# First stage of a gated attention kernel: one norm pass, router logits beside the values, expert weights on another queue

## What was changed

The second pass of sums is dropped. The second variance is worked out from the first one on small tiles, and GpSimd multiplies `xn` by it to give `xn2`. For batch 0 ScalarE applies the first norm, for the other three VectorE does. `gate_w` times gamma stands beside the value columns of `wqkv_sb`, so that one product gives values and raw logits; the router scales them and adds the part of beta. The turns and copies of `xn2` and the separate logit products go. GpSimd fills each value tile after a power instead of all at the end. On SyncE's queue the first round's maxima are served before the bias rows, features and values of group 2; a round's maxima are loaded by two transfers instead of four; the expert weights are loaded by GpSimd's queue after the router has given its slots. The router starts at slot -8 instead of in front of the slots.

```diff
-        A_BANKS, V_BANK, LOGIT_BANK = 5, 5, 7
+        A_BANKS, V_BANK = 5, 5
+        V_TILES = ((0, 1, 2), (3, 4, 5), (6, 7))
+        VC = D + E
...
-            a_pieces += [("x", b, c) for c in range(2)] + [("norm2", b - 1, c) for c in range(2) if b > 0]
             a_pieces += [(what, b, c) for c in range(2) for what in ("q", "k")]
-            a_pieces += [("norm2", b, c) for c in range(2) if b == B - 1]
-            a_pieces += [("v", b, c) for c in range(2)] + [("logits", n, 0) for n in (b - 1, b) if 0 <= n < b or n == B - 1]
-        a_fills = [piece for piece in a_pieces if piece[0] not in ("v", "logits")]
+            if b + 1 < B:
+                a_pieces += [("x", b + 1, c) for c in range(2)]
+            a_pieces += [("v", b, c) for c in range(len(V_TILES))]
+        a_fills = [piece for piece in a_pieces if piece[0] != "v"]
...
-        norms_before = {("x", 0): (0, 1), ("q", 0): (2,), ("q", 1): (3,)}
...
+        LATE_LOADS = 12
+        ROUTE_FROM = -8
+        ROUTE_EXP_AT = 0
...
-            for dst, src in ((bv_bc[:], bqkv[2 * D:3 * D].partition_broadcast(P)), (gate_sb[:], gate_w),
+            for dst, src in ((bv_bc[:], bqkv[2 * D:3 * D].partition_broadcast(P)),
...
-            load_bias_rows(slice(2, 4), rows_in)
-            load_features(0, 2)
-            load_values(0, 2)
...
-                    for v in (AFTER, BEFORE):
-                        sp.dma_start(qf[row:row + 3, hg, :, v, qh * HALF:(qh + 1) * HALF],
-                                     max_dram[qh, half]).then_inc(max_in[(2 * hg + qh) % 4], 16)
+                    sp.dma_start(qf[row:row + 3, hg, :, :, qh * HALF:(qh + 1) * HALF],
+                                 max_dram[qh, half].unsqueeze(2).broadcast_to([3, 2, 2, HALF])
+                                 ).then_inc(max_in[(2 * hg + qh) % 4], 16)
...
             load_maxima(0, 0, 0)
-            sp.dma_start(w1_sb[:].rearrange("p (e h) -> p e h", e=E),
-                         w1.rearrange("e d h -> d e h")).then_inc(weights_in, 16)
-            sp.dma_start(w2_sb[:].rearrange("p (m d) -> p m d", d=D),
-                         w2.rearrange("e (c p) d -> p (e c) d", p=P)).then_inc(weights_in, 16)
+            load_bias_rows(slice(2, 4), rows_in)
+            load_features(0, 2)
+            load_values(0, 2)
...
-            for n in range(2 * B - 2):
+                nc.gpsimd.tensor_tensor(rstd[:, n], rstd[:, n], power[:, 0:KT], ALU.pow).then_inc(rstd_ready, 1)
+
+            for n in range(B):
                 power_of(n)
-            fill_values()
+                if 0 < n <= VT:
+                    fill_values(n - 1)
             for b in range(B):
                 for s, split in ((0, q_split), (1, k_split)):
                     pool.wait_ge(mid_ready, 2 * b + 1 + s)
                     nc.gpsimd.tensor_tensor(parts[b][s][:, 2], qk32[:, b % 2, s], parts[b][s][:, 1],
                                             ALU.subtract).then_inc(split, 1)
-                if 2 * B - 2 + b < 2 * B:
-                    power_of(2 * B - 2 + b)
-                pool.wait_ge(v_read, 2 * b + 2)
+                pool.wait_ge(v_read, len(V_TILES) * (b + 1))
                 pool.dma_start(v_dram[b * HG * P:(b + 1) * HG * P].rearrange("(g p) c -> p g c", p=P),
                                v_tiles[b % VT].rearrange("p (g c) -> p g c", g=HG)).then_inc(v_stored[b % VT], 16)
-            pool.wait_ge(logit_ps, B)
+            pool.wait_ge(var2_step, 3)
+            rstd2 = rstd[:, B:].rearrange("p b t -> p (b t)")
+            nc.gpsimd.tensor_tensor(rstd2, rstd2, power[:], ALU.pow).then_inc(rstd2_ready, 1)
+            pool.wait_ge(rstd2_ready, 1)
+            for b in range(B):
+                pool.wait_ge(xn_ready[b], 1)
+                nc.gpsimd.tensor_tensor(xn2_3[:, b * KT:(b + 1) * KT], xn3[:, b * KT:(b + 1) * KT],
+                                        rstd[:, B + b].unsqueeze(2).broadcast_to(wide), ALU.mult).then_inc(norm2_ready, 1)
...
+            for b in range(B):
+                pool.wait_ge(proj_stored[b], 16 * STORES)
+            pool.dma_start(w1_sb[:].rearrange("p (e h) -> p e h", e=E),
+                           w1.rearrange("e d h -> d e h")).then_inc(weights_in, 16)
+            pool.dma_start(w2_sb[:].rearrange("p (m d) -> p m d", d=D),
+                           w2.rearrange("e (c p) d -> p (e c) d", p=P)).then_inc(weights_in, 16)
...
-                             (bias_rows[rows + 4:rows + 5], beta.unsqueeze(0)), (wqkv_sb[:], Wqkv)):
+                             (bias_rows[rows + 4:rows + 5], beta.unsqueeze(0)), (wqkv_sb[:, 0:3 * D], Wqkv), (gate_sb[:], gate_w)):
...
+                dve.wait_ge(rstd_ready, B)
+                second = rstd[:, B:]
+                nc.vector.tensor_tensor(second, moments[:, 0:B, :, 1], rstd[:, 0:B], ALU.mult).then_inc(var2_step, 1)
+                dve.wait_ge(var2_step, 1)
+                nc.vector.tensor_tensor(second, second, rstd[:, 0:B], ALU.mult).then_inc(var2_step, 1)
+                dve.wait_ge(var2_step, 2)
+                nc.vector.tensor_scalar(second, second, EPS, None, ALU.add).then_inc(var2_step, 1)
...
+                dve.wait_ge(v_ps, len(V_TILES) * b + c + 1)
+                bias = bv_bc[:].rearrange("p (g h c) -> p g h c", g=HG, c=HD)
+                for n, k in enumerate(tiles):
+                    dst = v_sb[b % VT][:, :, k, 0:GH * VW].rearrange("p g (h c) -> p g h c", c=VW)[:, :, :, 0:HD]
+                    src = ps[:, V_BANK + c, n * VC:n * VC + D].rearrange("p (g h c) -> p g h c", g=HG, c=HD)
+                    nc.vector.tensor_tensor(dst, src, bias, ALU.add)
+                if b == 0 and c == len(V_TILES) - 1:
+                    nc.vector.tensor_copy(beta_gate[:], ps[:, V_BANK + c, len(tiles) * VC:len(tiles) * VC + E])
+                at = (b * KT + tiles[0]) * E
+                nc.vector.tensor_copy(logits[:, at:at + len(tiles) * E].rearrange("p (t e) -> p t e", e=E),
+                                      ps[:, V_BANK + c, 0:len(tiles) * VC].rearrange("p (t e) -> p t e", e=VC)[:, :, D:]
+                                      ).then_inc(v_read, 1)
...
-            late = (2 * B - 2, 2 * B - 1)
-            for i in range(2 * B - 2):
-                norm_sums(i)
-                if 0 < i <= B:
-                    norm_shift(i - 1)
-                elif i > B:
-                    norm_apply(i - 1)
-                if i == 1:
-                    dve.wait_ge(bias_turned, 1)
...
-            norm_apply(2 * B - 3)
...
+            norm_sums(2)
+            norm_apply(1)
+            norm_sums(3)
+            norm_apply(2)
+            norm_apply(3)
             for b in range(B):
                 split(b)
-                if 2 * B - 3 + b in late:
-                    norm_apply(2 * B - 3 + b)
-                for half in range(2):
-                    values(b, half)
-                if 2 * B - 2 + b in late:
-                    norm_sums(2 * B - 2 + b)
+                if b == 0:
+                    dve.wait_ge(late_in, 16 * LATE_LOADS)
+                for c in range(len(V_TILES)):
+                    values(b, c)
+                if b == 0:
+                    second_variance()
...
-                dve.wait_ge(logit_ps, B)
-                yield from link(v.tensor_copy(logits, ps[:, LOGIT_BANK, 0:T * E]))
+                dve.wait_ge(v_read, len(V_TILES) * B)
+                dve.wait_ge(rstd2_ready, 1)
+                dve.wait_ge(v_stored[2], 16)
+                rstd2 = rstd[:, B:].rearrange("p b t -> p (b t)")
+                yield from link(tt(by_e(logits), by_e(logits), over_e(rstd2), ALU.mult))
+                beta_part = beta_gate[:].unsqueeze(1).broadcast_to([P, T, E])
+                yield from link(tt(by_e(logits), by_e(logits), beta_part, ALU.add))
                 yield from link(reduce(small[0], by_e(logits), AX.X, ALU.max))
                 tt(by_e(logits), by_e(logits), over_e(small[0]), ALU.subtract).then_inc(shifted, 1)
-                for _ in range(ROUTE_EXP_AT + 4):
+                for _ in range(ROUTE_EXP_AT + 3 - (ROUTE_FROM + 3)):
                     yield
                 dve.wait_ge(route_exp, 1)
...
-                    if i == 0 and 0 < slot < BATCH_SLOTS:
+                    if i == 0 and ROUTE_FROM <= slot < BATCH_SLOTS:
...
-                    pe.wait_ge(a_read, a_place["norm2", b, 1] + 1)
-                    for j in range(KT):
-                        at = (b * KT + j) * E
-                        i = mm(ps[:, LOGIT_BANK, at:at + E], xn2T[b % 2][:, j * P:(j + 1) * P], gate_sb[:], start=True, stop=True)
-                    i.then_inc(logit_ps, 1)
...
+                    for n, k in enumerate(tiles):
+                        i = mm(ps[:, V_BANK + c, n * VC:(n + 1) * VC], xnT[b % 2][:, k * P:(k + 1) * P], wqkv_sb[:, 2 * D:],
+                               start=True, stop=True)
+                    if b == 0 and c == len(V_TILES) - 1:
+                        at = len(tiles) * VC
```

(132 more changed lines are left out.)

## What the kernel has to compute

```python
xn = layernorm(x)                                  # eps 1e-5
qkv = xn @ Wqkv + bqkv                             # 16 heads of 8
s = softmax(q @ k.T / sqrt(8) - slope_h * |i - j|) @ v   # per head, over 1024 keys
s = s @ Wout + bout
xn2 = (xn - mean(xn)) / sqrt(var(xn) + 1e-5)       # the norm of the second branch
xg  = xn2 * gamma + beta
p = softmax(xg @ gate_w)                           # 8 experts, the best 2, weights made to sum to 1
f = sum over the 2 chosen e of w_e * (gelu(xg @ w1[e] + b1[e]) @ w2[e] + b2[e])
out = x + s * silu(f + xn)
```

## Baseline

| what | before |
|---|---|
| median of 3 runs | 968.5 us (968.16 to 968.79) |
| the profiled execution: its time / its span | 970.14 us / 968.3 us |
| PE busy | 900.4 us (93%) |
| DVE busy | 806.1 us (83%) |
| ACT busy | 703.5 us (73%) |
| POOL busy | 240.0 us (25%) |
| chain that ended last | PE 70%, DVE 17%, DMA 5%, ACT 3%, SPq 2%, issue 2% |

### Profiler output for the unedited kernel

The page is one execution under the profiler, slowest core; times in us unless marked ns, Lnnn a source line. Parts: engine busy times, 40 slices in busy tenths (PEclk is TensorE's granted clock), DMA queues, the critical chain, the costliest instruction groups (busy, mean ns, idle before and its releaser), DMA issues.

```text
span 968.3 us, 28671 instructions
## 1 busy us (share of the span) xinstructions
PE 900.4 (93%) x11418; PEld 524.1 (54%) x11419; DVE 806.1 (83%) x1225; ACT 703.5 (73%) x1468; POOL 240.0 (25%) x258
## 2 busy tenths in 40 slices
PE   3879599999899999999999999989999999999996
PEld 2663244454444445454444444479999954454453
DVE  7989499999799999999999999954444479999774
ACT  6740288787688888888888888865555588887874
POOL 4760000000377600000000000012222247778400
PEclk9785599999999999999999999999999999999999
DMA  9699750303542430303113030312222123111051
GB/s 195 207 296 326 174 124 4 62 4 85 198 115 63 103 58 8 62 5 63 35 32 62 3 63 4 72 42 66 65 65 65 60 59 77 37 47 40 11 133 44
DMA packets 56369, 78.26 MB, mean 81 GB/s; under 512 B 9857, under 2 KB 34982, under 8 KB 56150
## 3 DMA queue, kind: packets, MB, share of 16 engines
q1 hardware_dynamic: 47608, 54.74, 24.5%
q0 software_dynamic: 8304, 21.64, 6.8%
q10 hardware_dynamic: 346, 0.28, 0.1%
HBM read 44.12 MB, written 32.51 MB: 79 GB/s over the span
## 4 chain that ended last, share of the span: by engine, by line
PE 70%; DVE 17%; DMA 5%; ACT 3%; SPq 2%; issue 2%; POOL 0%; DVEq 0%; ACTq 0%
PE ps L1177 24%; PE ps L1129 16%; PE ps L1107 9%; DVE row_max L904 8%; PE ps L1265 7%; PE ps L1274 7%; PE ps L1092 4%; DVE xn L746 2%; ACT work L660 2%; DMA max_dram<-max_rows 2%; PE ps L1153 2%; DVE stats L732 1%; DMA qf<-max_dram 1%; DMA k_dram<-attn 1%; SPq L451 1%
## 5 line engine op out<-in xcount | busy, mean ns | idle before, releaser
L660 ACT ACTIVATE work<-ps 128x512 f32<-128x512 f32 x1024 | 555.7, 597 | 138.1 <-PE ps L1092 87.9
L904 DVE TENSOR_REDUCE row_max<-ps 128x1 f32<-128x1024 f32 x512 | 614.0, 1221 | 47.8 <-PE ps L1092 34.7
L1129 PE MATMUL ps<-qf,kf 63*128 63x512 bf16 (+4 forms) x1536 | 337.5, 310 | 16.8 <-DMA qf<-max_dram 15.8
L1107 PE MATMUL ps<-kf,qf 60*128 60x512 bf16 (+4 forms) x1536 | 343.7, 320 | 5.9 <-DVE row_max L904 5.2
L1177 PE MATMUL ps<-work,vg 128*32 128x256 f32 x4096 | 328.6, 393 | 5.7 <-issue 3.6
L1129 PEld LDWEIGHTS ps<-qf,kf 63*128 63x128 bf16 x1536 | 92.8, 94 | 220.7 <-ACT work L660 170.5
L1092 PE MATMUL ps<-ahead_sb,diag 64*128 64x64 f16 x2560 | 193.6, 191 | 0.0
L1092 PEld LDWEIGHTS ps<-ahead_sb,diag 64*128 64x128 f16 x2560 | 160.1, 96 | 46.9 <-issue 3.6
L578 POOL DMA_DIRECT2D slot_y<-slot_out x71 | 38.3, 540 | 408.8 <-DVE slot_out L1013 408.6
L1107 PEld LDWEIGHTS ps<-kf,qf 60*128 60x128 bf16 x1536 | 106.3, 95 | 42.2 <-DVE row_max L904 20.4
L705 ACT ACTIVATE work<-ps,bias_cols 128x128 f32<-128x128 f32 x284 | 81.1, 368 | 63.9 <-PE ps L1265 63.8
(11 more groups left out here) (148 smaller groups left out, 528.4 us busy)
## 6 DMA issues: line engine op xcount, KB each, us to landing
qf<-q_dram SPq DMA_DIRECT2D x64, 192.0 KB, 5.4
kf<-k_dram SPq DMA_DIRECT2D x32, 192.0 KB, 6.2
slot_x<-picked POOLq DMA_DIRECT2D x1, 4608.0 KB, 14.9
slot_in<-slot_x SPq DMA_DIRECT2D x71, 64.0 KB, 1.8
slot_y<-slot_out POOLq DMA_DIRECT2D x71, 64.0 KB, 1.8
xn<-in_L_attn_x SPq DMA_DIRECT2D x8, 512.0 KB, 6.2
vg<-v_dram SPq DMA_DIRECT2D x16, 236.0 KB, 6.8
v_dram<-work POOLq DMA_DIRECT2D x3, 944.0 KB, 8.6
```

The costliest lines, as they stand in the source:

```text
L660: nc.scalar.activation(probs[:, slot % 2, h], ps[:, t % T_BANKS, :], ACT.Exp).then_inc(exp_done, 1)
L904: reduce(row_max[:, r % 2, h, qt % QT:qt % QT + 1], ps[:, pair(u):pair(u) + 2, :].rearrange("p b q -> p (b q)"), AX.X, ALU.max).then_inc(s ...
L1107: i = mm(bank[:, a - first:z - first], q[:, BEFORE if past else AFTER, :], kf[rows, hg, h // 2, a:z], start=n == 0, stop=n == len(parts_of ...
L1129: i = mm(bank[:, a - first:z - first], keys, qf[rows, hg, h // 2, AFTER if past else BEFORE, a:z], start=n == 0, stop=n == len(parts_of) - ...
```

## On the chip

Change in run time: -2.8%.

The changed kernel takes 942.31 us (median of 4 runs, 939.04 to 945.88) against 968.33 us (967.64 to 968.79): ratio 0.9722, 95% interval 0.9700 to 0.9744, or 26 us less. The forecast was 950 us with a range of 943 to 958. The profiled execution took 940.8 us, its span 939.1 us.

What follows compares the result with a forecast made beforehand. Slot 0 was bounded by the later of VectorE's chain (92 us) and the stores with first maxima (93 us), moving 19.5 us from 112.5; less 1 us for GpSimd and router, 968.5 - 18.5 = 950 us, range 943 to 958.

Steps and rivals of the forecast that it cites:

- the main mechanism: Up to slot 0: two chains side by side; slot 0 moves from 112.5 to about 93 us, reaching the end.
- how much earlier the stores would end: Stores of q and k before slot 0: nearly full DMA, so only about 5 us earlier, 87 instead of 91.8 us.
- The second chain: VectorE's first stage and units: units start near 60 us instead of 70.8, 26 take 32 us, slot 0 near 92 us.
- the price of eight norm applications: VectorE's first stage: eight-tile applications at 4.2 to 6.5 us each, falling from four to three.
- The passes of sums: Second norm on VectorE: four passes go, each about 1.56 us for sums and 0.8 for the rest, together about 9.5 us.
- The order of the queue: Last store of k to slot 0: maxima ahead of group 2's loads, store 2 us, issuing 2.5, load 2.
- a full queue in front of the second round's maxima: Group 2's loads delay second-round maxima; if this and GpSimd's multiplications give back 23 us, it ends at 972; slower 0.04.
- attention is paced by the slots: After slot 0: the change hardly touches the slots, so the first stage's gain should reach the end.
- the 1 us taken off for GpSimd's multiplication and the router's steps: Beside the units: GpSimd's multiplication of xn2 and the router's steps now run there, costing 1 us of the gain.

## Looking back

### Why the prediction was wrong

The direction and the main mechanism were right, the size was not: 18.5 us were forecast and 26.0 us measured. The measured cause is that slot 0, the first slot of attention, starts at 85.9 us instead of 112.6, 26.7 us earlier, with almost the same distance to the end behind it. The forecast had 93 us for it.

**The step that failed: how much earlier the stores would end.** Slot 0 waits for the later of two chains: the stores of q and k with the transfers of the first row maxima behind them, and VectorE's first stage with the units behind it (the scores made ahead so that VectorE can take the maxima). The prediction had 93 us for the first and 92 for the second, so its sum went by the stores. It held that a nearly full DMA would let the last store land only 5 us earlier, near 87 us; it landed 10.8 us earlier, at 81.1. That is 5.9 of the about 7 us by which slot 0 came ahead of the forecast. The DMA did take some: the last cast of k came 16.7 us earlier and the last store 10.8, so the queue kept about 6 us. But it had idle room in the middle of the stage (DMA share 0.69 and 0.54 from 20 to 30 and 30 to 40 us before, 0.86 and 0.88 after), which earlier parts could fill. Two kernels, the changed one with work put back on VectorE, bear this out. With four passes of sums from 23 us on, the last cast came 7.3 us later, the shares fell to 0.52 and 0.76, and the last store landed 5.9 us later. With two groups of norm applications from 34 us on, the last cast came 7.8 us later, the shares stayed at 0.86 and 0.85, and the traffic ended only about 2 us later. Here a share near 1 in the last slices did not tell how much an earlier start brings; the idle room ahead of them did.

**The second chain was mis-sized as well: VectorE's stage was over-priced.** The prediction had the units start near 60 us; they started at 52.3. With units from 60 us on slot 0 could not have come before 92 us, whatever the stores did. It took the price of eight norm applications from the rows of the kernel before, 4.2 to 6.5 us, and counted three such groups in the new kernel. They cost 7.2 us together, 1.75 us for the first eight. In the kernel before the eight that took 6.48 us held one instruction of 4.76 us, and the other seven took about 0.34 us each. Tile `xn` of that kernel, in the stretch around 40.6 us, and GpSimd's timeline there:

```profile
L746 DVE TENSOR_SCALAR xn<-xn,moments,rstd x1: 4759/4759/4759, 40.3 to 40.3; 128x128 f32<-128x128 f32 x1
```

```profile
40.78 4.23 POOL L553 TENSOR_TENSOR w_sb<-w_sb 128x1024 bf16<-128x1024 f32 x2
```

That instruction ended at 45.1 us, GpSimd's two at 45.0: two such waits, 4.76 and 4.71 us, were most of what two of the four groups cost. The other two groups, 8.48 us for sixteen, look alike: several of their applications took 1.7 to 1.9 us while GpSimd filled value tiles (22.6 to 28.0 us). The price belonged to the neighbour, and moving the work away from it took the price away. With two groups put back beside GpSimd's operations in the changed kernel, eight took 5.8 us again and the kernel 6.1 us more. It was to be seen in the trace of the kernel before, in the spread of the durations behind a mean. The Trainium skill, page "SBUF — State Buffer", section "Who interferes with whom", has VectorE and GpSimd share a pair of ports, held for a whole instruction, with the other engine blocked; it counts `tensor_scalar` in its two-port mode among those that block. The trace agrees: 4.76 us for an instruction that took 0.34 us beside it.

One term was not in the sum. In the kernel before TensorE was busy with the last products for the router's logits from 65.3 to 69.1 us, and VectorE stood idle for 1.7 us before it could copy them and go on to the units; in the changed kernel the logits come with the values and nothing of this stands there.

**The passes of sums were priced about right.** 9.5 us were forecast for four. Put back without their results they took 7.3 us of VectorE's chain and made the kernel 8.5 us slower.

**The order of the queue was priced well.** From the last store to slot 0 the prediction allowed 6.5 us; it is 4.8, and was 20.8. With the order alone undone the kernel took 959.9 us, 17.6 us more.

**One condition was not priced.** The prediction named a full queue in front of the second round's maxima as the way to a slower kernel, but put it down to the bias rows and features and did not ask what the moved expert weights had to do with it. The order alone, in the kernel before, gained nothing (970.8 us, 2.2 more than the kernel before beside it), with slot 0 10.4 us earlier and a wait of 10.2 us before slot 8. The weights put back alone in the changed kernel gave 952.9 us; they cost 9 to 11 us, depending on whether the kernel before of that session (970.2 us) or of the first one is the measure. With order and weights both changed in the kernel before, 6.1 us were gained. The Trainium skill, page "DMA: Bandwidth & Descriptors", section "Two DMAs through the same engine are not ordered", says that descriptors of one queue on one DMA engine start in order but are pipelined. The runs agree with the first half: a store of 12 KB took 13.24 us behind the weights, and 2.69 and 1.38 us with nothing waiting ahead of it.

**The parts don't add up, and why.** Without the new order the rest is worth 8.6 us; the order with the moved weights is worth 6.1 us in the kernel before; together 26.0. Slot 0 waits for the later of the two chains, and the units hold up the transfers too, since the first round's maxima come from them. In the kernel before with the new order, 91.8 us plus the 4.8 us of the changed kernel's transfers would have been 96.6, but the maxima were only ready at 94.9 us and in place at 102.1, TensorE was done with its 26 units at 101.7, and slot 0 started at 102.2. Only with the shorter stage do both chains come down, to 84.1 and 85.8 us.

**Held up:** attention is paced by the slots after slot 0. For the 1 us taken off for GpSimd's multiplication and the router's steps no cost is seen (a unit took 1.22 us as before), but two other costs came: 2.06 us for one operation of the second variance and 2 us in each of two later subtractions, all beside GpSimd's operations.

What stays open: the changed kernel's four runs lie 6.8 us apart (four of the kernel before beside them 1.2, thirteen in a later session 5.2), with mean clocks from 0.967 to 0.973, the slower runs with the lower ones. The costs of what was put back are read a little high: in each of those four runs the profiled execution took 333.7 to 334.9 us from the first turn of the experts to the end, the changed kernel's 330.5 and the kernel before's 332.9. That difference is not explained, and it is of the size that separates 17.6 us from the 14.9 at slot 0, and 8.5 from 5.9. Moving the weights costs some microseconds where they load, between the router's slots and the experts: of what was gained by the router's slots the changed kernel has 1.4 us less at the experts, and the kernel before with order and weights changed 5 us less. How that is split between the lower clock, transfers and waits was not separated. The two-transfer form of the maxima and the turns and logit products that were dropped were not tried by themselves.

### What to carry to other kernels

Take a duration over to a changed kernel only after looking at its minimum and maximum and at what the neighbour engine ran then; a mean with a 14-fold outlier in it was a wait here. Look for idle room over the whole of a stage before calling its transfers limited. Before moving a small urgent transfer ahead in a queue, follow the queue to the next urgent one: what is passed over once may stand in front of the next. Where two chains meet, work out both, and look for a link between them, since cutting one alone brings only the distance to the other.

### Not expected of the hardware

- In the changed kernel an operation of VectorE on only 32 columns took 2.05 us, beside a sibling of 0.21 us, both with two inputs in SBUF. It ended at 30.86 us, as GpSimd's pair of operations (26.21 us, 4.60 us) did at 30.81. `bn_stats`, with one input, had a median of 0.27 to 0.28 us in every stretch looked at, also where GpSimd's pair ran beside it (0.272 us in the kernel before, 34.5 to 35.9 us).
- Issuing a transfer can stall its engine's queue: with the new order alone in the kernel before SyncE needed 9.9 us to issue a 12 KB store while the expert weights were under way, and 8.4 us with the weights put back in the changed kernel, against 0.33 us otherwise. The four transfers that load a round's maxima in the kernel before were issued in 0.69 to 0.85 us each without that.
- In the changed kernel the granted clock stayed at 1.2 GHz from 50 to 90 us although TensorE was busy 7 to 9 us of each 10, and rose once slots made it busy without a gap. It cost little there, as VectorE's 1.22 us for each unit set the pace (VectorE busy 9.7 and 9.9 us of 10 from 60 to 80 us).
